# Expert weights split during the attention, tokens' weights copied by DMA, and down matmuls ahead of up matmuls in a mixture-of-experts block

### Which function is being tuned?

```python
shared = _silu(xf @ Ws_up) @ Ws_down
aff = xf @ centroids.T
_, idx = jax.lax.top_k(aff + expert_biases, TOP_K)
sel = jnp.take_along_axis(aff, idx, axis=1)
w = jax.nn.sigmoid(sel)
w = w / (jnp.sum(w, axis=-1, keepdims=True) + 1e-08)
cw = jnp.zeros((T, E), dtype=x.dtype).at[jnp.arange(T)[:, None], idx].add(w)
h = jax.nn.silu(jnp.einsum('td,edf->etf', xf, W_up))
y = jnp.einsum('etf,efd->etd', h, W_down)
routed = jnp.einsum('etd,te->td', y, cw)
return (shared + routed).reshape(B, S, D)
```

### What does the change do?

The weights of each pair are loaded, split once by GpSimd during the attention, and stored to DRAM as high and low parts. In the expert stage they are loaded again and GpSimd only copies them to float32r. The tokens' weights are transposed in float32 and stored to DRAM; for each pair two DMAs copy them over 64 partitions each into `cb`, from which `weigh` reads, and the selection matmul is gone. Up products have four banks of PSUM in place of two. The shared expert comes first in each half, the two halves are one unrolled stream, and in each turn PE issues `down(v-3)` first and then `up(v)`.

```diff
+        w_two = sb("w_two", [128, 3, 512], f32r)
+        cb = sb("cb", [128, 3, 2048])
...
         @block.sync
...
+                m = split_of_step(s, 0)
+                if m is not None:
+                    if m >= 2:
+                        sp.wait_ge(w_split, m - 1)
+                    sp.dma_start(w_raw[:, m % 2, :], a["w_pairs"][m, :, :] if m < E // 2 else a["w_shared"]
+                                 ).then_inc(raw_ld[m % 2], 16)
+                m = split_of_step(s, 5)
+                if m is not None:
+                    sp.wait_ge(w_split, m + 1)
+                    sp.dma_start(w_dram[m, :, :], w_cut[:, m % 2, :]).then_inc(w_cut_out[m % 2], 16)
...
+            def load_parts(n):
+
+                if n >= 3:
+                    sp.wait_ge(w_two_full, n - 2)
+                sp.dma_start(w_in[:, n % 3, :], w_dram[(n - 1) % W_SETS, :, :]
+                             ).then_inc(w_ld[n % 3], 16)
+
+            def load_weights_of_tokens(n):
+
+                half, p = divmod(n, E // 2)
+                if n >= 3:
+                    sp.wait_ge(hw_done, units_of_pairs(n - 2))
+                for e in range(2):
+                    sp.dma_start(cb[F * e:F * e + F, n % 3, :],
+                                 cw_dram[2 * p + e:2 * p + e + 1, 2048 * half:2048 * half + 2048]
+                                 .to_broadcast([F, 2048])).then_inc(cb_ld[n % 3], 16)
+
+            def cw_to_dram(c):
+                sp.wait_ge(cwt_sb, c + 1)
+                if c % 4:
+                    sp.wait_ge(cw_out[c // 4], 16 * (c % 4))
+                sp.dma_start(cw_dram[:, 512 * c:512 * c + 512], cw_t[:, c % 2, :]).then_inc(cw_out[c // 4], 16)
...
         @block.tensor
...
+            def up(v):
+
+                half, p, q, n = unit(v)
+                w = v // 4
+                hi, lo = w_two[:, w % 3, 0:128], w_two[:, w % 3, 256:384]
                 if q == 0:
-                    if pair is None:
-                        pe.wait_ge(ws_split, 2)
-                    else:
-                        pe.wait_ge(up_split, half * (E // 2) + pair + 1)
-                if not skip:
-
-                    pe.wait_ge(hw_done, unit - 1)
+                    pe.wait_ge(w_two_full, w + 1)
+                if v >= 4:
+                    pe.wait_ge(h_act, v - 3)
                 tok = half * (T // 2) + 512 * q
                 for m, (w, x) in enumerate(((hi, x_hi), (hi, x_lo), (lo, x_hi))):
-                    last = nc.tensor.matmul(ring_b[:, q % 2, :], w, x[:, tok:tok + 512], start=m == 0, stop=m == 2)
+                    last = nc.tensor.matmul(banks[:, v % 4, :], w, x[:, tok:tok + 512], start=m == 0, stop=m == 2)
                 last.then_inc(h_full, 1)
-                if pair is not None:
-                    nc.tensor.matmul(ring_u[:, q % 2, :], w_sel[:, par, :], cw_t[:, tok:tok + 512],
-                                     start=True, stop=True).then_inc(cb_full, 1)
...
+            def down(v):
+                half, p, q, n = unit(v)
+                w = v // 4
+                hi, lo = w_two[:, w % 3, 128:256], w_two[:, w % 3, 384:512]
+                if half and p < 0:
                     pe.wait_ge(yt_taken, q + 1)
-                pe.wait_ge(lo_done, unit + 1)
+                pe.wait_ge(lo_done, v + 1)
                 for m, (w, h) in enumerate(((hi, hid_hi), (lo, hid_hi), (hi, hid_lo))):
-                    last = nc.tensor.matmul(acc[:, q, :], w, h[:, q, :], start=start and m == 0, stop=stop and m == 2)
+                    last = nc.tensor.matmul(acc[:, q, :], w, h[:, v % 4, :], start=p < 0 and m == 0,
+                                            stop=p == E // 2 - 1 and m == 2)
                 last.then_inc(dn_done, 1)
...
+            for v in range(UNITS + DOWN_LAG):
+                if v >= DOWN_LAG:
+                    down(v - DOWN_LAG)
+
+                q = v - (U_HALF + 1)
+                if 0 <= q < 4:
+                    finish(0, q)
+                if v < UNITS:
+                    up(v)
...
         @block.scalar
...
+            def gate(v):
+
+                act.wait_ge(h_full, v + 1)
+                if v >= 2:
+                    act.wait_ge(hw_done, v - 1)
+                nc.scalar.activation(hid[:, v % 2, :], banks[:, v % 4, :], ACT.Silu).then_inc(h_act, 1)
...
+            for v in range(UNITS + 1):
+                if v < UNITS:
+                    gate(v)
+                if v:
+                    high(v - 1)
...
         @block.vector
...
+            def weigh(v):
+
+                half, p, q, n = unit(v)
+                dve.wait_ge(h_act, v + 1)
+                if v >= 2:
+                    dve.wait_ge(lo_done, v - 1)
+                if p < 0:
+                    nc.vector.tensor_copy(hid_w[:, v % 2, :], hid[:, v % 2, :]).then_inc(hw_done, 1)
                 else:
-                    dve.wait_ge(cb_full, cb + 1)
-                    nc.vector.tensor_tensor(hid_w[:, q % 2, :], ring_u[:, q % 2, :], hid[:, q % 2, :], ALU.mult
-                                            ).then_inc(hw_done, 1)
+                    if q == 0:
+                        dve.wait_ge(cb_ld[n % 3], 32 * (n // 3 + 1))
+                    nc.vector.tensor_tensor(hid_w[:, v % 2, :], cb[:, n % 3, 512 * q:512 * q + 512], hid[:, v % 2, :],
+                                            ALU.mult).then_inc(hw_done, 1)
...
+                if v < UNITS:
+                    weigh(v)
+                if v:
+                    low(v - 1)
...
         @block.gpsimd
...
+            def split_weights(m):
+                pool.wait_ge(raw_ld[m % 2], 16 * (m // 2 + 1))
+                if m >= 2:
+                    pool.wait_ge(w_cut_out[m % 2], 16 * (m // 2))
+                nc.gpsimd.tensor_copy(w_cut[:, m % 2, 0:256].bitcast(f32r), w_raw[:, m % 2, :]).then_inc(w_high, 1)
+                pool.wait_ge(w_high, m + 1)
+                nc.gpsimd.tensor_tensor(w_cut[:, m % 2, 256:512], w_raw[:, m % 2, :], w_cut[:, m % 2, 0:256], ALU.subtract
+                                        ).then_inc(w_split, 1)
...
+            for n in range(2 * W_SETS):
+                pool.wait_ge(w_ld[n % 3], 16 * (n // 3 + 1))
+                if n >= 3:
+                    pool.wait_ge(dn_done, 4 * (n - 2))
+                nc.gpsimd.tensor_copy(w_two[:, n % 3, :], w_in[:, n % 3, :]).then_inc(w_two_full, 1)
```

More of the change, by code:

```diff
@@ L73, in host_constants @@
     corr = slopes[:, None, None].astype(np.float64) * (BETA - dist)
[L74 to L77, removed]
     return {
@@ L83, in host_constants @@
         "corr_mul": np.ascontiguousarray(np.exp(corr).astype(np.float32).transpose(1, 0, 2)),
-        "select": select,
         "ident32": np.eye(128, dtype=np.float32),
         "ident16": np.eye(128).astype(bf16),
-        "identh": np.eye(128, dtype=np.float16),
     }
@@ L108, in build @@
         k_dram = nc.dram_tensor("k_dram", [B, 2, HG, HD, NPART, HG, 512], bf16)
+        cw_dram = nc.dram_tensor("cw_dram", [E, T], f32)
+        w_dram = nc.dram_tensor("w_dram", [E // 2 + 1, 128, 512], f32)
         u_dram = nc.dram_tensor("u_dram", [NJ, 128, 512], f32)
@@ L117, in build @@
         ident16 = sb("ident16_sb", [128, 128], bf16)
-        identh = sb("identh_sb", [128, 128], f16)
         w_out = sb("w_out", [128, D])
@@ L131, in build @@
         rstd = sb("rstd", [128, NT])
+        w_raw = part_raw[:, 6144:7168].bitcast(f32).rearrange("p (a s) -> p a s", a=2)
+        w_cut = part_raw[:, 7168:9216].bitcast(f32).rearrange("p (a s) -> p a s", a=2)
+        w_in = part_raw[:, 6144:9216].bitcast(f32).rearrange("p (a s) -> p a s", a=3)
         u_sb = part_raw[:, 0:2048].bitcast(f32).rearrange("p (a s) -> p a s", a=2)
@@ L170, in build @@
         x_lo = sb("x_lo", [128, T], f32r)
-        cw_t = sb("cw_t", [128, T], f16)
+        cw_t = sb("cw_t", [64, 2, 512])
+        cb = sb("cb", [128, 3, 2048])
         cent_hi = sb("cent_hi", [128, 2 * E], f32r)
@@ L265, in build @@
         cw_done = sem("cw_done")
-        cw_hi_done = sem("cw_hi_done")
-        pool_chain = sem("pool_chain")
-        cw_split = sem("cw_split")
+        cw_out = [sem("cw_out0"), sem("cw_out1")]
+        cb_ld = [sem(f"cb_ld{i}") for i in range(3)]
         cwt_full = sem("cwt_full")
         cwt_sb = sem("cwt_sb")
[L271 to L274, removed]
+        raw_ld = [sem("raw_ld0"), sem("raw_ld1")]
+        w_high = sem("w_high")
         w_split = sem("w_split")
-        ws_split = sem("ws_split")
+        w_cut_out = [sem("w_cut_out0"), sem("w_cut_out1")]
+        w_two_full = sem("w_two_full")
+        w_ld = [sem(f"w_ld{i}") for i in range(3)]
         h_full = sem("h_full")
         h_act = sem("h_act")
-        cb_full = sem("cb_full")
         hw_done = sem("hw_done")
@@ L287, in build, with unit, split_of_step, units_of_pairs @@
         out_done = sem("out_done")
-        waited_pool = sem("waited_pool")
         block = ctx.enter_context(nc.Block())
         U_HALF = (E // 2 + 1) * 4
+        UNITS = 2 * U_HALF
         DOWN_LAG = 3
```

(203 more changed lines are left out.)

### What does the profiler show before the change?

One profiled execution on the slowest core, in us unless ns is written; L12 is line 12 of the kernel. 1 busy time (PEld: TensorE's weight loads), 2 busy tenths in 40 slices (PEclk: granted clock), 3 DMA queues, 4 the chain that ended last, 5 costly groups with the idle time before them and its releaser, 6 DMA issues. The chain is left out here.

```text
span 1264.0 us, 25602 instructions
## 1 busy us (share of the span) xinstructions
PE 1124.7 (89%) x7816; PEld 573.4 (45%) x7816; DVE 1035.8 (82%) x1996; ACT 920.2 (73%) x1741; POOL 406.6 (32%) x587
## 2 busy tenths in 40 slices
PE   4655999999999999999999975699999999999995
PEld 2321333333333333333333324477777766777773
DVE  3744999999999999999999927687877888887877
ACT  5433888878888888888888876566666667666665
POOL 2514323233223333333323233333333322333330
PEclk8867999999999999999999997799999999999998
DMA  7762233323333233323231000000000000000011
GB/s 220 203 158 64 54 89 79 95 74 84 76 88 86 72 88 79 95 71 92 71 89 39 26 27 18 11 23 24 26 26 26 26 16 21 26 26 26 25 55 34
DMA packets 74199, 79.88 MB, mean 63 GB/s; under 512 B 27636, under 2 KB 59252, under 8 KB 73588
## 3 DMA queue, kind: packets, MB, share of 16 engines
q1 hardware_dynamic: 74108, 78.73, 23.1%
HBM read 60.87 MB, written 17.04 MB: 62 GB/s over the span
## 5 line engine op out<-in xcount | busy, mean ns | idle before, releaser
L1097 DVE CUSTOM_DVE_ANT_0 junk<-ring_a,corr_add_sb 128x1024 bf16<-128x1024 f32 x512 | 601.7, 1217 | 81.4 <-PE ring_a L642 59.8
L950 ACT ACTIVATE probs<-banks 128x512 f32<-128x512 f32 x1024 | 539.8, 603 | 132.7 <-PE banks L672 132.1
L1366 POOL TENSOR_TENSOR probs<-probs,corr_mul_sb 128x256 f32<-128x256 f32 x256 | 186.5, 729 | 473.2 <-ACT probs L950 470.1
L672 PE MATMUL banks<-stack 60*128 60x128 bf16 (+3 forms) x1792 | 310.9, 291 | 23.9 <-DMA stack<-max_rows 16.8
L688 PE MATMUL banks<-probs,v_stage 128*32 128x512 f32 x2048 | 275.2, 610 | 8.6 <-issue 6.2
L672 PEld LDWEIGHTS banks<-stack 60*128 60x128 bf16 x1792 | 123.5, 94 | 310.4 <-ACT probs L950 252.8
L1013 ACT ACTIVATE hid<-banks 128x512 f32<-128x512 f32 x264 | 157.9, 598 | 131.0 <-PE banks L815 131.0
L1255 DVE TENSOR_TENSOR hid_w<-banks,hid 128x512 f32<-128x512 f32 x256 | 177.3, 693 | 86.5 <-ACT hid L1013 82.4
L629 PE MATMUL ring_a<-stack 58*128 58x512 bf16 x512 | 198.5, 390 | 39.1 <-DVE row_max L1097 24.0
L642 PE MATMUL ring_a<-stack 58*128 58x128 bf16 (+2 forms) x1280 | 200.7, 254 | 0.0
L1260 DVE TENSOR_TENSOR hid_lo<-hid_w,hid_hi 128x512 fp32r<-128x512 f32 x264 | 183.2, 694 | 0.1
(11 more groups left out here) (120 smaller groups left out, 897.0 us busy)
## 6 DMA issues: line engine op xcount, KB each, us to landing
stack<-k_dram SPq DMA_DIRECT2D x94, 96.0 KB
stack<-k_dram SPq DMA_DIRECT2D x31, 288.0 KB
u_dram<-part_raw SPq DMA_DIRECT2D x32, 256.0 KB, 2.2
w_raw<-in_w_pairs SPq DMA_DIRECT2D x64, 128.0 KB, 2.0
stack<-q_dram SPq DMA_DIRECT2D x30, 192.0 KB
stack<-q_dram SPq DMA_DIRECT2D x90, 64.0 KB
corr_add_sb<-in_corr_add SPq DMA_DIRECT2D x64, 64.0 KB, 2.8
stack<-in_k_rows SPq DMA_DIRECT2D x32, 120.0 KB
```

The lines of the kernel that those rows point to most:

```text
L672: last = nc.tensor.matmul(banks[:, entry % 3, 128 * lo:128 * lo + width], stack[64 * kh:64 * kh + ROWS_B, n % 3, kc:kc + 128], stack[64 * ...
L950: nc.scalar.activation(probs[:, s % NP_SLOTS, i, :], banks[:, b_entry["st", s, i] % 3, :], ACT.Exp).then_inc(st_free, 1)
L1097: nc.vector.tensor_tensor_reduce(out=junk[:, entry % 2, :], in0=ring_a[:, entry % 2, :], in1=corr_add[:, h, 896 - 128 * qt:896 - 128 * qt ...
L1366: nc.gpsimd.tensor_tensor(blk, blk, mul, ALU.mult).then_inc(diag_done, 1)
```

### How long did it take before?

| | before |
|---|---|
| median of 3 runs | 1268.91 us (1266.12 to 1269.23) |
| profiled execution: time, span | 1265.82 us, 1264.0 us |
| PE, DVE, ACT, POOL busy in the span | 89%, 82%, 73%, 32% |
| expert stage, 900 to 950 us: PE, DVE, ACT, POOL busy | 50.00, 40.07, 34.16, 18.47 us of 50 |
| the same stretch: granted clock, DMA | 1.00, 23 GB/s |
| joint of the halves, 1020 to 1050 us: PE busy | 24.69 us of 30 |
| DMA in the first fortieth of the span | 220 GB/s |

### Faster or slower?

The kernel now needs 8.4% more time.

The changed kernel took 1373.75 us (median of 4 runs, 1370.01 to 1376.4), the kernel before beside it 1267.51 us: a ratio of 1.084, 95% interval 1.0803 to 1.0878. The forecast of slower held; the time lies 39 us above the predicted 1335 us and outside the range of 1305 to 1368.

A forecast was written before the change was run, and what follows sets the result against it. PE, waiting every turn for the low part, was to pace the expert stage: 73 us more, less some 4 at the joint and 3 in routing, perhaps 2 more for splitting; 1335 us predicted, range 1305 to 1368.

The forecast's parts named there:

- The chain from up to down: Expert stage: a low part ends 2.22 us after the following unit's up matmuls, PE has 1.39 us of work, so waits.
- The period of a unit: Expert stage: two units take 2.22 + 0.05 + 1.50 = 3.77 us, a unit 1.89 us where it was 1.62.
- The copies of tokens' weights: Expert stage DMAs: about 1.3 MB every four units, 175 GB/s at 1.89 us, under the first slice's 220 GB/s.
- The end of routing: End of routing: two casts and a scaling go, 3 us less.
- The joint of the halves: Between the two halves of the expert stage, now one stream: some 4 us less.
- Splitting during the attention: Attention: the splitting of weights on GpSimd may cost 2 us.
- The way to the other side: Expert stage: low part ready within PE's turn, all units at 1.39 us, kernel about 1205 us; faster by over 0.3%: 0.09.

### Why was the prediction right in its direction and too small in its size?

The slower time, 1373.75 against 1267.51 us, has two causes of about equal weight; the prediction named the first and dismissed the second. The first is PE's new order. Put alone into the kernel before, with its selection matmuls and without any of the copies, down ahead of up made it 1.054 times as long, 1335.4 against 1265.8 us. The second is the place of small DMAs in SyncE's queue. With up put first again in the changed kernel, but its DMAs as they were, the time was 1329.9 us; with the DMAs issued earlier and down still first, 1331.3 us; with both mended, 1252.8 us, about 1% under the kernel before. So, with the other mended, the order costs 78.5 us and the queue 77.1 us. The order made the kernel slower, as forecast; the queue carried the time beyond the range.

- **The chain from up to down** was right. The prediction said that a low part ends 2.22 us after the following unit's up matmuls, that PE has 1.39 us of work to fill that, and that PE therefore waits every turn. In 200 us of the first half the weight load of every down waited for VectorE's low part (108 times, 67.7 us). PE itself idled only in every second turn (55 times, 33.3 us); the words "every turn" were too much, but the sum counted one wait in two units.
- **The period of a unit** was 1.89 us by the prediction and 1.84 in the trace. For two units the prediction added 2.22 us of latency, 0.05 us until PE starts, and 1.50 us for a down and an up with one late weight load. The trace has the same three terms, 2.13 + 0.05 + 1.50 = 3.68 us. Only the latency was mis-sized, by 0.09 us: the multiply, which now reads copied weights from SBUF in place of PSUM, starts 0.63 us after its SiLU and not 0.72. No run isolated why.
- **The copies of tokens' weights** were dismissed because 175 GB/s lie under the 220 GB/s of the span's first slice. This is the step that failed: it put their cost at nothing by their rate alone. The rate did suffice, but all these DMAs stand in SyncE's one queue, and what came behind a copy came late. In routing a 128 KB store of tokens' weights stood behind 3 MB of copies, and the first up matmul waited 13.6 us for it. In the second half the loads of the split weights stood behind copies that wait for VectorE, and PE's matmuls waited 21.7 us for them in 230 us. With only that order changed (stores of tokens' weights ahead of the copies, weight loads one set earlier), routing fell by 13.1 us and the second half by 32.6 us, and the time from 1373.75 to 1331.3 us. The page "DMA: Bandwidth & Descriptors" of the Trainium skill says, under "Two DMAs through the same engine are not ordered", that descriptors within one queue of one DMA engine start in order. The trace agrees as far as it can show it, with a 256 KB load landing 6.7 us (median) after its issue behind copies, and a 128 KB load 2.0 us in the kernel before.
- **The nearness of that 1331.3 us to the predicted 1335** is partly luck. Against the kernel before, the order added 53 us in the two halves where 73 were forecast (twice the first half's 243.9 - 217.2), the joint of the halves added 7 where 4 were to be saved, and the attention 9 where 2 were allowed. These misses cancel.
- **The end of routing**, forecast 3 us shorter, was 10.2 us longer; with the stores ahead of the copies it was 51.1 against 54.0 us, 2.9 shorter. The term was right and the queue covered it.
- **The joint of the halves** was to save 4 us. With the loads issued earlier, the second half is 13.0 us longer than the first (256.8 against 243.9); in the kernel before it was 6.1 us (223.3 against 217.2): the joint costs 7 us more. In the one stream, four transposes of sums wait for ScalarE's copies behind the units' own work, 0.98 us each; that is 3.9 us of it, and the rest stays open.
- **Splitting during the attention** was put at 2 us; the attention became 7.3 us longer. In the four kernels that split there it ended at 758.4 to 761.7 us, in the two that do not at 752.6 and 754.3. Between 100 and 740 us PE's weight loads waited 31.2 us for the DMA of the row maxima, before 21.3, which points to the added DMAs; no run isolated it.
- **The way to the other side**, all units at 1.39 us and 1205 us, needed both the old order and a queue that keeps up. With both, the kernel came to 1252.8 us, its units at 1.49 us in the first half, where VectorE's two operations alone take 1.45 us a unit.

### What carries over to other kernels?

Before moving a consumer ahead of a producer in a pipelined loop, add up the latency round the other engines and compare it with the work that is left between the two: here 2.13 us (2.22 by the trace before) against 1.39. The wait then set the pace, two units in 2.13 + 0.05 + 1.50 us, and taking a seventh of the matmuls away bought nothing. When a matmul is replaced by DMAs, a rate that fits is not enough: walk the issuing queue in order and ask of each small load what it stands behind and how many units ahead of its use it is issued. When two waits stand in one loop, mending one may show nothing in a stage until the other is mended too: with up first alone the second half stayed at 289 us, with the loads earlier as well it took 213.5.

### What did the runs show of the hardware that was not expected?

The granted clock went with the kind of wait. In the changed kernel's first half, with a weight load waiting 1.05 us in every second turn, the clock stood at 1.00 (the 2.4 GHz level); in its second half, where it also waited up to 2.5 us for weights, 50 us stretches show 0.90 to 0.97, and in the kernel with up first 0.86 to 0.88, after waits of up to 5.6 us. With the loads earlier the clock is back at 1.00 from 1100 us on. So a late load was paid twice, as a wait and as slower matmuls after it: with up first, after a wait of 5.14 us that ended at 1162.69, the matmuls start 0.43 us apart until 1166.27, where they had started 0.23 apart before it:

```profile
1155.99 0.40 PE L851 MATMUL banks<-x_hi,w_two 128*128 128x512 f32 x1
1156.23 0.39 PE L851 MATMUL banks<-x_lo,w_two 128*128 128x512 f32 x1
...
1162.69 0.80 PE L851 MATMUL banks<-x_hi,w_two 128*128 128x512 f32 x1 [5.14 <-POOL w_two L1405]
1163.28 0.63 PE L851 MATMUL banks<-x_lo,w_two 128*128 128x512 f32 x1
1163.71 0.63 PE L851 MATMUL banks<-x_hi,w_two 128*128 128x512 f32 x1
```

The broadcasting copies and the split weights together filled the DMA engines at 221 to 231 GB/s, share 0.97 to 1.03. In the same stretches VectorE's multiply, which reads the copied weights, took 721 to 755 ns in the mean, against 692 to 702 where the DMA engines were less full. VectorE was also nearly without idle time there, and no run separated the two.
